# Counting typed edges inside the attention layer's score loop, both types in one matrix

### What is the reference?

```python
# second graph layer: a softmax over the edges that end in a node, 8 relations, 8 heads
h_src, h_dst = h_all[edge_type_8, src], h_all[edge_type_8, dst]
scores = einsum('ehd,hd->eh', h_src, attn_src) + einsum('ehd,hd->eh', h_dst, attn_dst)
scores = where(scores > 0, scores, 0.2 * scores)
amax = maximum(segment_max(scores, dst), 0.0)
w = exp(scores - amax[dst]);  w = w / (segment_sum(w, dst) + 1e-12)[dst]
out = segment_sum(h_src * w[..., None], dst)
# a dense attention layer stands between; then the third graph layer
agg = zeros_like(x)
for et in (0, 1):
    w = (edge_type_2 == et)
    msg = segment_sum(x[src] * w[:, None], dst)
    recv = segment_sum(w, dst) > 0
    agg = where(recv[:, None], msg, agg)
inp = concatenate([agg, x], -1)      # then two three-layer networks, one per node type
```

### Which lines change?

An edge's mark is now 1 for type 0 and 32768 for type 1, and the source one-hot is multiplied with it, so that one product sums both types in one matrix. Both one-hots and the products go into the score loop, one tile behind the turn; the destination one-hot and its turn are in half precision, and turn and score product share one PSUM bank and one eviction. The ninth column leaves the maximum search. In the dense layer between, VectorE splits the matrix (how often 32768 is held, and the rest) and TensorE turns it. The third graph layer's loop is gone. The score loop, the split and the turn, and what goes:

```diff
@@ score loop, TensorE @@
+            for b in range(W + 2):
+                pe.matmul(PS[b][0:P, :], zeros_16[:, 0:P], zeros_16[:, 0:512], start=True, stop=False)
+            bk = PS[W + 2]
             def scores(i, b):
                 w = window_of(pe, i, b, 1)
-                if tile := tile_at(i, b):
-                    _, t, s = tile
+                new, old = tile_at(i, b), tile_at(i, b, 1)
+                if new:
+                    _, t, s = new
                     pe.wait_ge(sem("l1s_onehots"), t + 1)
-                    wait_over(pe, "l1s_copied", t - 1)
-                    pe.transpose(PS[s % 2][0:P, 0:128], oh[:, s % 3, :], ident[:, :]).then_inc(sem("l1s_turned"), 1)
-                if tile := tile_at(i, b, 1):
-                    i1, t, s = tile
-                    pe.wait_ge(sem("l1s_copied"), t + 1)
-                    wait_over(pe, "l1s_picked", t - 1)
-                    pe.matmul(PS[2 + s % 2][:, 0:NR * NH], ohT1[:, s % 2, :], s16_any[:, ds(pe.scalar_reg_alu(ALU.logical_shift_right, w, 2), NR * NH)],
-                              start=True, stop=True).then_inc(sem("l1s_product"), 1)
-            tiles(pe, scores, 3)
-            edge_max_tensor(pe, 0, NH + 1, mv1, sc1)
+                if old:
+                    _, t1, s1 = old
+                    pe.wait_ge(sem("l1s_seen"), t1 + 1)
+                    ins = pe.matmul(bk[:, 0:NR * NH], seen[0:P, s1 % 3, 64:192],
+                                    s16_any[:, ds(pe.scalar_reg_alu(ALU.logical_shift_right, w, 2), NR * NH)], start=True, stop=True)
+                if new:
+                    ins = pe.matmul(bk[:, 64:192], oh16[:, s, :], turner, start=True, stop=True)
+                ins.then_inc(sem("l1s_turned"), 1)
+                if old:
+                    pe.wait_ge(sem("l1s_sources"), t1 + 1)
+                    pe.matmul(PSUM[0:P, ds(w, 512)], oh16[:, s1, 0:P], oh_from[:, s1, 0:512], start=False, stop=False)
+                    pe.matmul(tails[0:P, ds(pe.scalar_reg_alu(ALU.logical_shift_right, w, 2), TAIL)], oh16[:, s1, 0:P],
+                              oh_from[:, s1, 512:N], start=False, stop=False).then_inc(sem("l1s_counted"), 1)
+            tiles(pe, scores, 1)
+            for b in range(W + 2):
+                ins = pe.matmul(PS[b][0:P, :], zeros_16[:, 0:P], zeros_16[:, 0:512], start=False, stop=True)
+            ins.then_inc(sem("counts_done"), 1)
+            pe.wait_ge(sem("counts_taken"), W + 2)
+            edge_max_tensor(pe, 0, NH, mv1, sc1)
@@ score loop, ScalarE @@
-                act.wait_ge(sem("l1s_turned"), t + 1)
-                wait_over(act, "l1s_product", t - 1)
-                act.activation(ohT1[:, s % 2, :], PS[s % 2][0:P, 0:128], ACT.Copy).then_inc(sem("l1s_copied"), 1)
+                if old and new:
+                    _, t, s = new
+                    act.wait_ge(sem("l1s_turned"), t + 1)
+                    wait_over(act, "l1s_picked", t - 3)
+                    act.activation(seen[:, s % 3, :], bk[:, 0:192], ACT.Copy).then_inc(sem("l1s_seen"), 1)
...
+            act.wait_ge(sem("counts_done"), 1)
+            for w in range(W):
+                act.activation(adj[:, w, 0:512], PS[w][0:P, :], ACT.Copy).then_inc(sem("counts_taken"), 1)
...
@@ score loop, VectorE @@
-                    wait_over(dve, "l1s_turned", t - 2)
-                    onehot_of(dve, t, s % 3).then_inc(sem("l1s_onehots"), 1)
+                    wait_over(dve, "l1s_counted", t - U + 1)
+                    dve.tensor_scalar(oh16[:, s, :], iota_16[:, :], field(t, DLOC), None, ALU.is_equal).then_inc(sem("l1s_onehots"), 1)
+                    dve.tensor_scalar(oh_from[:, s, :], numbers, field(t, SRC), edge_mark[:, ds(t, 1)], ALU.is_equal, ALU.mult)\
+                        .then_inc(sem("l1s_sources"), 1)
                 if tile := tile_at(i, b, 2):
                     _, t, s = tile
-                    dve.wait_ge(sem("l1s_product"), t + 1)
+                    dve.wait_ge(sem("l1s_seen"), t + 2)
                     wait_over(dve, "l1s_reduced", t - 1)
                     dve.tensor_tensor(picked[:, s % 2, :].rearrange("p (r h) -> p r h", r=NR),
-                                      PS[2 + s % 2][:, 0:NR * NH].rearrange("p (r h) -> p r h", r=NR),
+                                      seen[:, (s + 1) % 3, 0:NR * NH].rearrange("p (r h) -> p r h", r=NR),
...
@@ dense layer between: TensorE after the slice logits, VectorE before them (ScalarE evicts the turned matrix) @@
+            pe.wait_ge(sem("matrix_ready"), 1)
+            pairs = [(ws, wd) for ws in range(W) for wd in range(W)]
+            for g in range(7):
+                turn(pe, "adjT", g, [((P * j, P), adj[:, wd, P * ws:P * ws + P]) for j, (ws, wd) in enumerate(pairs[4 * g:4 * g + 4])])
+            link(dve.tensor_scalar(once, adj, 10000.0, 1.0 / ONCE, ALU.subtract, ALU.mult))
+            link(dve.tensor_scalar(once, once, ROUND, ROUND, ALU.add, ALU.subtract))
+            link(dve.tensor_reduce(several, once, AX.X, ALU.max))
+            link(dve.tensor_scalar(several, several, 0.0, None, ALU.is_equal))
+            for w in range(W):
+                ins = dve.scalar_tensor_tensor(adj[:, w, :], adj[:, w, :], several[:, w:w + 1], once[:, w, :], ALU.mult, ALU.add)
+            ins.then_inc(sem("matrix_ready"), 1)
@@ third graph layer: the loop goes, on TensorE and VectorE @@
-            def body(i, b):
-                w = window_of(pe, i, b, 1)
-                if tile := tile_at(i, b, 1):
-                    _, t, s = tile
-                    pe.wait_ge(sem("l2_onehots"), t + 1)
-                    pe.matmul(PSUM[0:P, ds(w, 512)], oh_to[:, s % 3, 0:P], oh_from[:, s % 3, 0:512], start=False, stop=False)
-                    pe.matmul(tails[0:P, ds(pe.scalar_reg_alu(ALU.logical_shift_right, w, 2), TAIL)], oh_to[:, s % 3, 0:P],
-                              oh_from[:, s % 3, 512:N], start=False, stop=False).then_inc(sem("l2_product"), 1)
-            tiles(pe, body, 1)
...
-                wait_over(dve, "l2_product", t - 2)
-                dve.tensor_scalar(oh_to[:, s % 3, 0:P], iota_16, field(t, DLOC), typ[:, ds(t, 1), 0], ALU.is_equal, ALU.mult)
-                dve.tensor_scalar(oh_from[:, s % 3, :], numbers, field(t, SRC), None, ALU.is_equal).then_inc(sem("l2_onehots"), 1)
```

More of the change, by code:

```diff
@@ L138, in blobs @@
             ("W_out", rowsplit(i["L1_ffn_W_out"])), ("b_out", row(i["L1_ffn_b_out"])),
-            ("temp", per_row(i["L1_ffn_temperature"]))]
+            ("temp", per_row(i["L1_ffn_temperature"])), ("nodes16", node_numbers())]
     b[4] = [("W0", stack(i["L2_gnn_W0"])), ("W1", stack(i["L2_gnn_W1"])), ("W2", stack(i["L2_gnn_W2"])),
-            ("b0", col(i["L2_gnn_b0"])), ("b1", col(i["L2_gnn_b1"])), ("b2", row(i["L2_gnn_b2"])), ("nodes16", node_numbers())]
+            ("b0", col(i["L2_gnn_b0"])), ("b1", col(i["L2_gnn_b1"])), ("b2", row(i["L2_gnn_b2"]))]
     b[5] = [("W1", rowsplit(i["L2_ffn_W1"])), ("b1", col(i["L2_ffn_b1"])), ("Wg", rowsplit(i["L2_ffn_Wg"])),
@@ L200, in build @@
         small = sb("small", [128, 56])
-        A_SIZE, B_SIZE = 21340, 23904
+        A_SIZE, B_SIZE = 21338, 23904
         arena = [sb("arena_gnn", [128, A_SIZE]), sb("arena_ffn", [128, B_SIZE])]
@@ L295, in build @@
             if l == 4:
-                plan("adjT", 7, "act")
                 plan("sinceT", 2, "act")
@@ L319, in build @@
                 plan("seg_ends0", 1, "act")
-                plan("scoreT0", 2 * (NH + 1), "act")
+                plan("scoreT0", 2 * NH, "act")
                 plan("ends0", 4, "act")
                 plan("carry0", 4, "act")
-                plan("amax0", 2 * (NH + 1), "act")
+                plan("amax0", 2 * NH, "act")
             if l == 3:
@@ L327, in build @@
                 plan("slice", W, "dve")
+                plan("adjT", 7, "act")
                 plan("swT", W, "act")
@@ L400, in build @@
         ROUND = 1.5 * 2.0 ** 23
+        ONCE = 32768.0
         dst_all = srt[:, :, DST - 1]
+        edge_mark, single_mark = (typ[:, :, :].rearrange("p t k -> p (t k)")[:, k * T:k * T + T] for k in range(2))
         def field(t, f):
@@ L451, in build @@
         ntype = sb("ntype", [P, W])
-        iota_16 = sb("iota_16", [128, P + 1], f16)[:, 0:P]
+        iota_16 = sb("iota_16", [128, 128], f16)
         BANK_G = 6
@@ L574, in sort_vector @@
             dve.tensor_scalar(iota_w, iota[:, 0:P], float(W), None, ALU.mult)
-            dve.tensor_copy(iota_16, iota[:, 0:P])
+            dve.tensor_copy(iota_16[:, :], iota[:, 0:128])
             link(dve.memset(wid[:, :], 0.0))
@@ L1020, in l0_vector @@
             dve.scalar_tensor_tensor(idx_hs[:, :], srt[:, :, TYPE8 - 1], float(N), srt[:, :, SRC - 1], ALU.mult, ALU.add)
-            for k in range(2):
-                ins = dve.tensor_scalar(typ[:, :, k], srt[:, :, TYPE2 - 1], float(k), None, ALU.is_equal)
-            ins.then_inc(sem("indices_ready"), 1)
+            dve.tensor_scalar(edge_mark, srt[:, :, TYPE2 - 1], 0.0, None, ALU.is_equal)
```

(88 more changed lines are left out.)

### What did one profiled run look like?

One profiled execution on the slowest core, in us unless ns is written; L12 is line 12 of the kernel. 1 busy time (PEld: TensorE's weight loads), 2 busy tenths in 40 slices (PEclk: granted clock), 3 DMA queues, 4 the chain that ended last, 5 costly groups with the idle time before them and its releaser, 6 DMA issues.

```text
span 2263.4 us, 36933 instructions
## 1 busy us (share of the span) xinstructions
PE 1803.1 (80%) x7082; PEld 1230.5 (54%) x7083; DVE 1222.7 (54%) x4123; ACT 560.8 (25%) x1944; POOL 620.3 (27%) x659
## 2 busy tenths in 40 slices
PE   3677777777799977773877778899999999977779
PEld 3333333333567855552434544677887777753357
DVE  8875555555222145547874477111452888775643
ACT  4002222222333333332232100312451111111021
POOL 0027777776000057760000000000001555530000
PEclk7559999999989865555998765998999999988989
DMA  4016666666210367771652000401462788981300
GB/s 173 0 44 171 171 168 170 168 170 157 119 75 0 106 185 209 199 199 44 179 155 101 0 0 0 172 1 61 144 206 74 239 243 266 296 254 77 105 7 12
DMA packets 174436, 289.82 MB, mean 128 GB/s; under 512 B 24788, under 2 KB 138087, under 8 KB 171561
## 3 DMA queue, kind: packets, MB, share of 16 engines
q1 hardware_dynamic: 135494, 166.19, 22.3%
q0 software_dynamic: 38880, 122.88, 20.0%
HBM read 229.14 MB, written 59.83 MB: 128 GB/s over the span
## 4 chain that ended last, share of the span: by engine, by line
PE 48%; issue 15%; DVE 12%; POOL 10%; DMA 10%; ACT 3%; DVEq 2%; POOLq 0%; ACTq 0%; SPq 0%
PE PSUM L773 14%; PE PSUM L751 11%; DMA arena_gnn<-xn_tab,arena_gnn 5%; POOL arena_gnn L894 5%; PE PSUM L847 4%; PE PSUM L1958 4%; POOL arena_gnn L905 4%; DMA arena_gnn<-h_tab,idx_hs 3%; PE PSUM L1960 3%; PE PSUM L1959 3%; PE PSUM L1710 2%; DVE arena_gnn L1520 2%; POOL arena_gnn L802 2%; PE PSUM L1953 1%; DMA he_tab<-arena_gnn 1%
## 5 line engine op out<-in xcount | busy, mean ns | idle before, releaser
L802 POOL DMA_INDIRECT arena_gnn<-kv_tab,idx_src x162 | 153.5, 948 | 846.4 <-DMA kv_tab<-arena_gnn 727.4
L847 PE MATMUL PSUM<-arena_gnn,oh 128*125 128x264 f32 (+1 forms) x648 | 194.5, 436 | 56.1 <-DVE arena_gnn L2056 29.1
L802 POOL DMA_INDIRECT arena_gnn<-h_tab,idx_hs x162 | 154.5, 953 | 297.0 <-DMA h_tab<-arena_gnn 242.5
L773 PE MATMUL PSUM<-arena_ffn 128*125 128x256 f32 (+1 forms) x1080 | 234.9, 376 | 1.1 <-ACT arena_ffn L760 1.1
L773 PEld LDWEIGHTS PSUM<-arena_ffn 128*125 128x125 f32 x1080 | 202.2, 194 | 31.6 <-ACT arena_ffn L760 2.1
L894 POOL DMA_INDIRECT arena_gnn<-in_blob_dram,idx_src x162 | 154.3, 952 | 197.4 <-DVE typ L613 146.9
L929 PE MATMUL PSUM<-arena_gnn 128*128 128x256 f32 x324 | 113.5, 432 | 110.2 <-ACT arena_gnn L964 109.8
L847 PEld LDWEIGHTS PSUM<-arena_gnn,oh 128*125 128x125 f32 x648 | 98.1, 190 | 152.5 <-issue 151.9
L817 DVE TENSOR_SCALAR oh<-iota,srt 128x125 f32<-128x125 f32 x486 | 149.3, 308 | 35.0 <-PE PSUM L847 20.4
L905 POOL DMA_INDIRECT arena_gnn<-xn_tab,arena_gnn x162 | 153.9, 950 | 49.4 <-issue 49.4
L847 PE MATMUL PSUM<-arena_gnn 128*125 128x512 f32 x324 | 165.8, 594 | 0.0
(11 more groups left out here) (349 smaller groups left out, 3361.9 us busy)
## 6 DMA issues: line engine op xcount, KB each, us to landing
he_tab<-arena_gnn SPq DMA_DIRECT2D x162, 128.0 KB
arena_gnn<-he_tab SPq DMA_DIRECT2D x162, 128.0 KB, 2.1
arena_ffn<-in_blob_dram SPq DMA_DIRECT2D x10, 2048.0 KB, 12.5
msg_tab<-arena_ffn SPq DMA_DIRECT2D x162, 64.0 KB
arena_gnn<-since_tab SPq DMA_DIRECT2D x27, 384.0 KB, 4.4
enc_tab<-arena_gnn SPq DMA_DIRECT2D x27, 384.0 KB, 2.8
arena_gnn<-msg_tab SPq DMA_DIRECT2D x81, 128.0 KB
arena_gnn<-enc_tab SPq DMA_DIRECT2D x81, 128.0 KB
```

Source lines behind the costliest of these rows:

```text
L773: ins = pe.matmul(bank(stage, v)[0:P, 0:n], a[:, k, P * v:P * v + P], w[:, k, :], start=k == 0, stop=k == K - 1 and bias is None)
L802: pool.indirect_dma_start(buf[:, b, :], None, table, bass.IndirectOffsetOnAxis(ap=idx[:, t:t + 1], axis=0)).then_inc(sem(f"gathered{b}"), 16)
L847: pe.matmul(PSUM[0:P, ds(w, n)], onehot, part, start=False, stop=False).then_inc(sem(loop + "_product"), 1)
```

### How fast was the old version?

| | before |
|---|---|
| median of 3 runs | 2261.49 us (2260.3 to 2271.74) |
| profiled execution, its own time | 2265.16 us |
| its span | 2263.4 us |
| TensorE matmuls busy | 1803.1 us, 80% |
| VectorE busy | 1222.7 us, 54% |
| ScalarE busy | 560.8 us, 25% |
| GpSimd busy | 620.3 us, 27% |
| mean granted TensorE clock | 0.855 |

### What was expected?

It took the old counting stage to lie on the path and GpSimd's gathers to pace the score loop, with TensorE slightly over them at half clock: 2261.5 - 136 + 20 + 4 - 4 + 8, about 2154 us, likely 2126 to 2188.

### Did it help?

Change in run time: -3.1%.

The changed kernel takes 2196.02 us (median of 4 runs, 2194.76 to 2197.27) against 2263.48 us of the kernel before on the same chips. The ratio is 0.969, 95% interval 0.967 to 0.9709: 67 us faster, where 107 were forecast, and 8 us above the upper end of the range.

What follows compares the result with a forecast made beforehand.

Steps and rivals of the forecast that it cites:

- What bounds the old counting, and what its stage is worth: Old source-counting stage, 1284 to 1414 us: hangs only on TensorE and VectorE; removing it takes about 136 us off the path.
- What the split and the closing of the banks cost: Split: some 12 us, within VectorE's 24.5 us wait; closing seven banks behind the score loop: about 4 us, given back.
- a colder clock behind it: Dense layer: turning the matrix there, and a colder clock where the long loop was, may together cost 8 us.
- That TensorE would come to about 1.4 us a tile at the half clock: Score loop: TensorE swaps a 0.54 us turn for about 0.2 plus 0.80 of counting products, some 1.4 us a tile.
- The turn alone was put at 0.2 us: Score loop: the half-precision turn takes perhaps 0.2 us, replacing a float32 turn of 0.54 us.
- VectorE was put near 1.1 us a tile: Score loop: a source one-hot of 0.38 us brings VectorE near 1.1 us a tile, just inside the gathers' pace.
- the tile would cost this sum, 0.12 us more than the gathers' 1.27, 20 us over the loop: Score loop: TensorE's half-clock work exceeds the gathers' 1.27 us, adding 0.12 us a tile, 20 us in all.
- at the full clock it fits: Score loop: at full clock TensorE's work per tile stays within the gathers' 1.27 us.
- The way to slower that the prediction named: Score loop: products, evictions, gathers in series, 2.07 us a tile; loop +130 us, kernel about 2264; slower by over 0.5%: 0.02.

### Why was the prediction right in direction and too low in time?

In what follows the turn is the product that turns a tile's one-hot of the destinations, the score product multiplies the turned one-hot with the scores per node, the two counting products add a tile to the matrix of edge counts, and the eviction is ScalarE's copy of turn and score product out of their PSUM bank.

**What bounds the old counting, and what its stage is worth: right.** The prediction took the old stage to lie wholly on the path and to be worth about 136 us (its own figures, 142 less 4, give 138). From the matmul that ends the dense layer to the first node turn behind the old stage the chain of waits fell from 142.2 to 5.0 us, so 137.2.

**What the split and the closing of the banks cost: small, and smaller than said.** The splitting of the matrix takes 11.2 us of VectorE (1.8, 1.8, 3.4, 0.2 and 4.0), where 12 were put in, and fills the time in which VectorE waited for the slice logits of the dense layer: that wait fell from 24.5 to 14.1 us, as forecast.

```profile
L1709 DVE TENSOR_TENSOR arena_ffn<-PSUM,arena_ffn 125x512 f32<-125x512 f32 x5 | 3.4, 686 | 14.1 <-PE PSUM L1613 14.1
```

From the loop's last product to the first message sum the time changed by -0.9 us, and from there to the end of the dense layer by +0.4, where 0 was put in for the one, and 8 for the other together with a colder clock behind it. No row stood behind the 8; what is left for all the rest of the kernel is -0.7 us.

**That TensorE would come to about 1.4 us a tile at the half clock: right as a sum of work.** After the change the chain of waits gives it 0.68 for the score product, 0.11 for the turn, 0.43 and 0.10 for the two counting products, 1.32 us, at a granted clock of 0.50, which is the level of 1.2 GHz. The turn alone was put at 0.2 us without a row, and takes 0.31 there, most of it beside other products. VectorE was put near 1.1 us a tile, where its rows add up to 1.02, and was busy 0.93.

**The step that failed is the next one: that the tile would cost this sum, 0.12 us more than the gathers' 1.27, 20 us over the loop.** It cost 1.72 us where it had been 1.31, and the last score product came 68 us later. The prediction added up what each engine has to do per tile and took the largest sum for the pace. It did not follow the order in which the new loop hands a tile over. In that loop the turn of a tile and the score product of the tile before it stand in one PSUM bank and leave in one eviction. The product needs the eviction before; the turn stands behind the product and writes the bank that this eviction reads. So per tile: eviction 0.33 us, 0.50 until TensorE has started on it, product 0.48, turn and the start of the next eviction 0.43. That is 1.74 us in a tile at 903 us and 1.72 on the mean, with TensorE, the busiest engine, busy 0.74 of the time.

**The main cause of the measured outcome: the change takes 137 us of the old stage off the path and gives 68 back, and these 68 come from this ring of TensorE and ScalarE through one bank and one eviction.** With two banks and the product two tiles behind, and the same number and size of instructions in the loop, the kernel took 2132.64 us, 63 us less than the change, and the loop ran at 1.32 us a tile as before the change (1.31), also from 950 to 1005 us, where the granted clock read 0.50. Its last score product came at 1019.5 us, against 1018.1 before the change and 1086.1 with it. With the counting products left out the kernel took 2188.33 us: their work is worth some 8 us. With the same counting products moved between score product and turn it took 2266.91 us: the whole gain of the change was gone, for an order alone. TensorE's work cannot be the limit where taking 0.53 of its 1.32 us away gains 8 us and reordering it loses 71.

The Trainium skill, page "PSUM — Partial Sum Buffer", section "PSUM bank collisions raise a hardware error", says that TensorE may not write a bank while ScalarE reads the same partitions of it, and that a kernel should guard PSUM by bank and quadrant of partitions, or simply by bank. No run here shows that error. What the second bank is worth by itself no run shows either: the 63 us were won by two banks and a longer lag together. By the code, and not tested, one without the other leaves the ring closed: with one bank the turn must wait for the eviction that reads it, and with a lag of one tile the product needs the last eviction itself.

**The clock is the second part, not the first.** The prediction left the outcome to it ("at the full clock it fits"). With a product of zeros added per tile the granted clock in the loop read 0.78 to 0.81 instead of 0.51, the ring at the full level was 1.33 to 1.42 us in five tiles of six, and the kernel took 2167.79 us, 28 us less than the change. But with two banks the loop reached the old pace at 0.55 to 0.57. The Trainium skill, page "TensorE: Matmul & The Clock Gate", section "A second HAM failure mode: psum-queue depth-cycling", describes a kernel in which short idle times of TensorE between groups of matmuls made the clock go back and forth between its two levels. The run with the product of zeros agrees: from 869 to 881 us, before the clock fell, it read 1.00 with TensorE busy 0.64 of the time, and from 882 to 898 us, before it rose again, 0.50 with TensorE busy 0.99. The change itself does not show it: idle 0.41 us a tile before the score product, it stood at 0.50 to 0.51 all through the loop.

**The way to slower that the prediction named,** products, evictions and gathers one after another at 2.07 us a tile and about 2264 us, was the right kind of mechanism with too many links: the counting products ran beside the ring. Moved into it, between score product and turn, they made the tile 2.18 us and the kernel 2266.91.

Left open: how much shorter the ring could be with one bank. In the tile at 903 us, 0.50 us pass between the eviction's end (903.09) and the score product (903.59). In that time TensorE's queue records the wait (903.1) and three register instructions of the score product's line (903.3, 903.4 and 903.5); in the code its address is worked out behind the wait, and so inside the ring. Working the address out ahead of the wait was not tried.

### What carries over to other kernels?

When work moves into a loop that is paced by something else, two sums are needed: the work of each engine per step, and the length of every ring, that is, of each path that leads from an instruction back to itself one step later through buffers that must be emptied. Two results that share a bank and an eviction tie their producers together; here a second bank and one step more of lag cost no instruction in the loop and opened the ring. Where no engine is busy all the time and all wait for one another, look for a ring first, and test it by reordering the same instructions.

### What was not expected of the hardware?

- From the end of ScalarE's eviction to the start of TensorE's product on it went 0.47 to 0.51 us in most tiles of every kernel with one bank, at either clock level; VectorE started on the same eviction after 0.16 us (903.09 to 903.25 in the change).
- More work made TensorE faster: one product of zeros per tile took the granted clock from 0.51 to 0.78 and more. The busy share of the whole stretch, 0.80 against 0.74, hides how: it mixes stretches at the half level (0.99 in one) and at the full one (0.64). The score loop before the change was busy 0.79 and stood at 0.50.
- The chain of waits put TensorE's idle 0.4 us per tile under "issue". With the counting products taken out or moved, the idle time before the same product was put down to the eviction.
- The half-precision source one-hot over 626 columns took 0.468 us on the mean in the score loop, against 0.378 us in the loop of its own. GpSimd's gathers beside it are not the reason for most of this: in the four tiles after the last gather it still took 0.44 us. About one tile in six took 0.63 us. It now has a second operand per row; what that costs by itself was not tried.
